# Filler products of zeros and in other counts, and coefficients ahead of summands, in the head of a displaced depthwise convolution

**Trace summary.** How to read it: one execution, slowest core, us unless ns; L and a number is a source line. 1 busy time by engine, 2 the same in 40 slices (tenths; PEclk the granted TensorE clock), 3 DMA queues, 4 the chain that set the end, 5 groups by cost and what they waited for, 6 DMA issues and landing times.

```text
span 1188.4 us, 114107 instructions
## 1 busy us (share of the span) xinstructions
PE 1167.6 (98%) x50576; PEld 1137.2 (96%) x50576; DVE 912.1 (77%) x1327; ACT 793.6 (67%) x921; POOL 976.5 (82%) x1741
## 2 busy tenths in 40 slices
PE   9999999999999999999999999999999999999997
PEld 8999999999999999999999999999999999999997
DVE  8787778777878777787777778778777777877773
ACT  4666766667666767666666666776667676666754
POOL 7878888888888887888889788888978878888884
PEclk9999999999999999999999999999999999999999
DMA  8799999999999999999999999999999999999956
GB/s 268 269 383 382 362 350 354 351 351 343 350 342 351 348 348 344 348 350 345 345 351 344 356 338 356 347 349 351 345 348 348 349 344 356 346 339 352 352 196 212
DMA packets 409761, 402.94 MB, mean 339 GB/s; under 512 B 16528, under 2 KB 409744, under 8 KB 409744
## 3 DMA queue, kind: packets, MB, share of 16 engines
q1 hardware_dynamic: 204944, 201.41, 52.1%
q10 hardware_dynamic: 204800, 201.36, 49.4%
HBM read 201.38 MB, written 201.33 MB: 339 GB/s over the span
## 4 chain that ended last, share of the span: by engine, by line
PE 87%; POOL 4%; issue 3%; ACTq 3%; ACT 2%; DVE 1%; POOLq 0%; DVEq 0%
PE ps L659 57%; PE ps L670 27%; ACTq L606 3%; PE ps L651 2%; POOL t_full L255 1%; PE ps L719 1%; POOL norm L316 1%; DVE stats L454 1%; ACT x L600 1%; ACT ay L560 1%; POOL rstd L300 1%; POOL summands L274 0%; POOL summands L276 0%; POOL xin L307 0%; POOL spread L296 0%
## 5 line engine op out<-in xcount | busy, mean ns | idle before, releaser
L659 PE MATMUL ps<-ay,norm 32*128 32x128 f32 x24608 | 756.4, 274 | 9.4 <-ACT x L600 8.9
L659 PEld LDWEIGHTS ps<-ay,norm 32*128 32x128 f32 x24608 | 717.1, 187 | 19.3 <-issue 11.3
L582 ACT ACTIVATE y<-ps 128x1536 f32<-128x1536 f32 (+1 forms) x256 | 330.2, 1290 | 247.7 <-PE ps L659 247.5
L454 DVE BATCH_NORM_STATS2 stats<-xin 128x6 f32<-128x512 f32 x768 | 487.6, 692 | 2.4 <-DMA xin<-in_x_dram 2.3
L670 PE MATMUL ps<-ax,y 64*64 64x64 f32 x24576 | 403.8, 220 | 1.5 <-issue 1.5
L670 PEld LDWEIGHTS ps<-ax,y 64*64 64x64 f32 x24576 | 384.6, 135 | 18.7 <-issue 1.8
L482 DVE TENSOR_TENSOR xin<-ps,xin 128x1024 f32<-128x1024 f32 x256 | 313.3, 1224 | 89.2 <-PE ps L670 88.3
L316 POOL TENSOR_SCALAR norm<-xin,rstd,bias 128x768 f32<-128x768 f32 x256 | 261.5, 1024 | 117.3 <-PE ps L659 100.0
L307 POOL TENSOR_TENSOR xin<-x,xin 128x512 f32<-128x512 f32 x256 | 320.4, 1274 | 7.4 <-ACT x L600 7.2
L571 ACT ACTIVATE norm<-xin,bias,rstd 128x768 f32<-128x768 f32 x256 | 261.7, 1022 | 35.1 <-issue 34.2
L600 ACT ACTIVATE x<-ps 128x512 f32<-128x512 f32 x256 | 151.1, 590 | 84.9 <-PE ps L670 83.3
(11 more groups left out here) (58 smaller groups left out, 268.2 us busy)
## 6 DMA issues: line engine op xcount, KB each, us to landing
xin<-in_x_dram SPq DMA_DIRECT2D x512, 384.0 KB, 6.9
out_dram<-xin ACTq DMA_DIRECT2D x512, 384.0 KB, 7.3
off<-in_L_conv_offset_dram SPq DMA_DIRECT2D x1, 48.0 KB, 3.3
```

What stands on the lines that cost most here:

```text
L454: nc.vector.bn_stats(stats[:, s // PAIR % RING, s % PAIR, n, :], xin[:, s].rearrange("p (g q) f -> p q f g", g=GROUPS)[:, n]).then_inc(bn_ ...
L582: nc.scalar.activation(y[:, v].rearrange("p k r a m -> p a (k r) m")[:, 0:lanes], ps[:, v, 0:lanes, 0:POS * P].rearrange("p a (n m) -> p a ...
L659: last = nc.tensor.matmul(ps[:, v, a, P * k:P * (k + 1)], norm[rows, v, r, P * k:P * (k + 1)], ay[rows, k, r, :], start=(r == 0), stop=(r ...
```

**Timings so far.**

| | before |
|---|---|
| median of 3 runs | 1190.19 us (1190.17 to 1192.34) |
| profiled execution | 1190.19 us, span 1188.4 us |
| TensorE busy | 1167.6 us, 98% |
| VectorE, ScalarE, GpSimd busy | 912.1, 793.6, 976.5 us |
| mean granted clock of TensorE | 0.999 |
| DMA | 402.94 MB, mean 339 GB/s |

**Computes.**

```python
cpp = C // P                      # 384 // 48 = 8
off_round = jnp.round(offset)
disp = _displace(x.reshape(B, P, cpp, h, w), off_round.astype(jnp.int32)).reshape(B, C, h, w)
sub = offset - lax.stop_gradient(off_round)
d = field[None] + sub[:, None, None, :]
kernel = jnp.exp(-jnp.sum(d * d, axis=-1) / (2.0 * SIGMA ** 2))
kernel = kernel / jnp.sum(kernel, axis=(1, 2), keepdims=True)
kw = jnp.repeat(kernel, cpp, axis=0)[:, None]
out = lax.conv_general_dilated(disp, kw, window_strides=(1, 1), padding=[(c, c), (c, c)], feature_group_count=C, ...)
...
# group norm: G=32, eps=1e-5, over (C // G, H, W)
x = x + _L0_conv_ref(_gn(x), L0_conv_offset)
```

**Patch.** The filler tile holds 0.0 in place of 0.7. The three groups of filler passes have 10, 4 and 2 passes in place of 7, 3 and 1. In GpSimd's head the coefficients of pair 1 are made before the summands of pair 2 and no longer after them.

```diff
@@ GpSimd, ahead of the loop
             make_summands(1, 1, early=True)
-
+            coefficients(1, 1, early=True, used=False)
             make_summands(2, 2)
-            coefficients(1, 1, early=True, used=False)
@@ VectorE, at the start
-                dve.memset(idle[:], 0.7).then_inc(idle_made, 1)
+                dve.memset(idle[:], 0.0).then_inc(idle_made, 1)
@@ TensorE, ahead of the loop
             pe.wait_ge(idle_made, 1)
-            idle_products(7, 1)
+            idle_products(10, 1)
             pe.wait_ge(filled, FILLS)
             pe.wait_ge(first_summands, 1)
             sum_stats(0)
-            idle_products(3, 1)
+            idle_products(4, 1)
             pe.wait_ge(first_sums, 1)
             begin_even(1)
             pe.wait_ge(first_summands, 2)
             sum_stats(1)
-            idle_products(1, 0)
+            idle_products(2, 0)
             with pe.Fori(1, TOTAL + 1, PAIR) as one:
                 two_steps(one)
```

**After the run.** Run time went up by 0.57%.

| | before | after |
|---|---|---|
| median | 1191.01 us (1190.17 to 1192.34, 6 runs) | 1197.2 us (1196.0 to 1200.99, 6 runs) |
| ratio | | 1.0057, 95% interval 1.0044 to 1.0072 |
| profiled execution | 1190.19 us, span 1188.4 us | 1197.39 us, span 1195.6 us |
| TensorE busy | 1167.6 us | 1174.4 us |

The ratio is taken over all nine executions of the kernel after (1196.0 to 1200.99), the median over six of them, so the ratio is not the quotient of the two medians. By the ratio the kernel is slower by 5 to 9 us in 1191. The chain that ended last, from the page of after, has the same shape as the earlier trace rows: the loop is the same work on the same bound.

A forecast was written before the change was run, and what follows sets the result against it. The prediction took TensorE to bound the steady loop, so only its later entry from the head counts: 5.2 us from filler passes plus 2.6 from GpSimd's order make 7.8, forecasting 1197.8 us, range 1191 to 1200.

The forecast's parts named there:

- TensorE bounds the loop, and a delay of its entry is not given back: Steady loop: TensorE is busy 98% of the span, without long gaps, so no slack returns a delay from the head.
- The first sums slip by 5.2 us and VectorE's statistics with them: Head, first filler group: ten slow passes end near 18.3 us, not 13.1, delaying sums and statistics by 5.2 us.
- Four passes end near 25.7 us, later than the normalised tile, and this is hidden again behind the third summands: Head, second filler group: four passes of 1.75 us outlast the normalised tile (23.9), but the third summands hide this.
- The order of coefficients and summands adds 2.6 us to the 5.2: GpSimd's head: pair 1's coefficients now precede the third summands, adding 2.6 us; with 5.2 that sums to 7.8 us.
- What the two last passes might have added, 0.7 us: Head, last filler group: up to 0.7 us more than the 7.8 if its two passes run slowly.
- Earlier coefficients might help the third tile: Head, third tile: should earlier coefficients help it too, the time ends a little under 1190 us; faster had chance 0.08.
- The way to the other side: Head fillers: zeros bring the faster level early, ten passes take 11.1 us, order costs about 2; 1192 us, same 0.26.
- The size: Whole kernel: 1197.8 us forecast, range 1191 to 1200 us; chance of slower 0.66.

**Why the prediction was right, and where it was not.**

The main cause is the three more filler passes ahead of the first sums. A pass of 16 products takes 1.72 us here, so ten end at 18.3 us and seven at 13.1, and the summands that TensorE should sum next are ready at 12.85. VectorE then waits 5.86 us for the sums and GpSimd 6.44, and the head moves as a whole, where the head is the chain of first work ahead of the loop. With ten passes in this one group and nothing else changed, the sums came 5.12 us late and the kernel took 1.0032 times as long (1.0020 to 1.0043), 3.8 us; the whole change took 1.0057 (1.0044 to 1.0072), 6.8 us.

- **TensorE bounds the loop, and a delay of its entry is not given back.** Right for the changed kernel and for three of the four parts that made the head late; the fourth speaks against it. The start of each pair's sums on TensorE tells how late it is. In the profile of the changed kernel it was 7.71 us late at the fourth pair and 7.22 at the last, with ten passes alone 5.10 and 4.75, with the new order alone 5.40 and 5.65. With the three counts alone 6.48 us at the fourth pair became 3.39, and the time over seven executions was only 3.2 us longer (1.9 to 4.5). The same counts with zeros in the tile took 5.2 us longer (3.7 to 6.9), 5.69 us late at the fourth pair and 5.14 at the last. With zeros in the filler tile and nothing else changed, the head was as before and the last sums came 1.32 us earlier than in the profile before. The loop thus drifts by one to three microseconds between profiles, and one profile's end is no measure of a part of this change. Why it drifts was not tested. TensorE's waits hold only a part of it: between 50 and 1150 us it stood idle for 10.3 us in the profile before and for 9.2 with the counts alone, 1.1 of the 3.1 us that this kernel made good.

- **The first sums slip by 5.2 us and VectorE's statistics with them.** Right: 5.11 us. The speed of the pass was taken from the slow passes, 1.72 us, not from the single fast one of 1.11 us, and the value in the tile made no difference to it (416 ns a product with either). VectorE's stream of statistics began at 21.23 in place of 16.12.

- **Four passes end near 25.7 us, later than the normalised tile, and this is hidden again behind the third summands.** Right as to the times: the first row products ran at 25.52, and TensorE then waited 1.87 us for the third summands.

- **The order of coefficients and summands adds 2.6 us to the 5.2.** Right as a path through GpSimd, and a little short: the summands of pair 2 began at 31.73 in the changed kernel and, as the row below shows, at 28.80 with the three counts alone. That is 2.93 us, and with the 5.11 of VectorE's stream it makes 8.04; the third sums were 8.03 late (forecast 7.8).

```profile
28.80 0.21 POOL L274 TENSOR_SCALAR summands<-stats 128x24 f32<-128x24 f32 x1 [2.90 <-DVE stats L454]
```

But as the cost of the order this term was mis-sized. With the counts alone the third sums were already 6.12 late, not 5.2, as TensorE's own fillers and row products ended at 30.4 us, after the old order's summands (29.4). So beside them the order adds 1.9 us there and 1.2 at the fourth pair: the two overlap, and the later of two paths counts. In a head that is otherwise as before, the order alone cost more, 4.5 us by the time (1.0038, 1.0025 to 1.0051). Its profile shows 2.9 us of later summands, and 2.1 us of TensorE products at the slow level, which there lasted until some 33 us in place of 20.8. The forecast had no term for a late step, and whether the order caused it is not shown. What the two last passes might have added, 0.7 us, did not come: in the changed kernel the pair took 2.02 us, at the fast level.

- **Earlier coefficients might help the third tile.** They did not: GpSimd began its half at 34.00 us in place of 27.06, after waiting 1.69 us for TensorE.

- **The way to the other side: zeros bring the fast level early, and the time is 1192.** It did not happen, and the kernel before with nothing but zeros in the filler tile shows it: a first group of 12.27 us as before, 416 ns a product, ratio 0.9998 (0.9989 to 1.0007).

- **The size.** 1197.8 us was forecast, 1197.2 measured. That the head was late as forecast is no luck, as both terms held along GpSimd's path (5.11 and 2.93 us for 5.2 and 2.6). That the time met the forecast within 0.6 us is in part luck, since a loop that drifts by one to three microseconds could have moved it by more. The baseline's median over six runs was 0.8 us above the one that the forecast started from; the measured ratio is 6.8 us with an interval of 5.2 to 8.6, against 7.6 forecast.

Left open: why the fast level comes when it does (below), why the counts alone cost less time than their head was late, and how the 6.8 us of the whole divide between counts and order more finely than the intervals: counts 1.9 to 6.9 over both measurements, the rest the order.

**What to carry to other kernels.**

Filler work on an engine whose queue is in order is harmless only as long as it ends before the real work's operands arrive: time a pass in the trace, at the speed that it has there, and compare its end with the operand's time; here three extra passes of 1.72 us came back as 5.11 us in the head. Where two parts of a change delay the same instruction, don't add what each costs alone (6.12 and 3.18 us here, against 8.03 together) but take for each path when it ends, and the later one counts. And when a loop drifts by microseconds from run to run, read a part of a small change from the first iterations of the trace, and let only the interval over several runs speak for the time.

**What the runs showed of the hardware.**

A filler product takes 416 ns early in the head and 270 later, with either value in its tile. These are taken here as the lower and the higher of TensorE's two clocks, 1.2 and 2.4 GHz, by the durations alone: the granted-clock column reads 1.00 in the stretches of the head at either speed. In these stretches of the profile before (time, products with their count, granted clock, DMA share, GB/s) the count alone shows it:

```profile
19.00:20.00 1.00, 1.00 (x20) 1.00 1.11 350
...
22.00:23.00 1.00, 1.00 (x44) 1.00 1.10 347
```

The Trainium skill (page "TensorE: Matmul & The Clock Gate", section "Seeing it yourself") warns that the recorded clock events have been seen to be unreliable on this chip. The trace agrees, by 416 against 270 ns at a granted clock of 1.00.

By such counts in stretches of a quarter of a microsecond, the step came in the eight profiles at about 20.8 us (the kernel before, and the one with zeros alone), 26.1 (the three new counts with zeros), 27.3 (the kernel after, and the new counts with 0.7), 28.2 (no fillers), 30.7 (ten passes in the first group alone) and 33.0 (the new order alone). In none did it come during the fillers ahead of the first real row products, although in the seven kernels that have them these ran almost without a gap from 1.1 us to between 18.8 and 25.5. It came 0.6 to 14 us after the first row products began: without fillers 9.5 us, with fillers between 0.6 and 7 us in six profiles and 14 in one. Whether the fillers help it at all is therefore open, and so is what sets it. The latest of these steps lengthened the third set of row products by 2.1 us: 64 products took 6.23 us in place of 4.09.
